# Four late experts in fp16 halves, chain chunks in finished experts' slots, parity keys on GpSimd

## The diff under test

Expert 12 joins the experts whose gate and up weights are cut into fp16 halves, so there are eight pieces of 128x512 instead of six; the fourth home is slot 4. The turns in which pieces and chunks are made shift. The chain's chunks 5 to 10 no longer reuse the staging buffers: they land in the parts of slots 1 to 5 that no late half fills, after expert 5's down product, and are read from there. The four parity-key products go from VectorE to GpSimd. The copy of the attention values' low half goes from turn 8 to turn 4, and the second centring from turn 6 to turn 10. The sums of the norm weights are taken over 48 and 24 columns instead of 32 and 16, the squares' sums of the moment before the aggregate over 160 columns instead of 48, and the ten filling products behind the aggregate are gone, with the copy of its mean.

```diff
-LATE_SPLITS = (13, 14, 15)
-LATE_HOMES = (1, 2, 3)
-PIECES_AT = {8: (0,), 9: (1,), 10: (2, 3), 11: (4, 5)}
-CHUNK_LOWS_AT = {6: (0,), 7: (1, 2), 8: (3,), 11: (4,), 13: (5, 6), 14: (7,), 17: (8, 9, 10)}
-PIECE_LOWS_AT = {9: (0, 1), 10: (2,), 11: (3,), 12: (4, 5)}
+CHUNK_ORDER = (1, 2, 0, 3, 4, 5, 6, 7, 8, 9, 10)
+CHUNK_HOMES = ((1, 2), (2, 2), (3, 2), (4, 2), (5, 0), (5, 1))
+LATE_SPLITS = (12, 13, 14, 15)
+LATE_HOMES = (1, 2, 3, 4)
+PIECES_AT = {7: (0,), 8: (1,), 9: (2, 3), 10: (4,), 11: (5, 6), 12: (7,)}
+CHUNK_LOWS_AT = {6: (1, 2), 7: (0, 3), 8: (4,), 11: (5,), 13: (6,), 14: (7,), 17: (8, 9, 10)}
+PIECE_LOWS_AT = {8: (0,), 9: (1, 2), 10: (3,), 11: (4,), 12: (5, 6), 13: (7,)}
 ROW_LOWS_AT = 14
 GROUP = 3
-GROUPS = [range(0, 2), range(2, 5), range(5, 8), range(8, 11), range(11, 13), range(13, 16)]
+GROUPS = [range(0, 2), range(2, 5), range(5, 8), range(8, 10), range(10, 12), range(12, 13), range(13, 16)]
 PS = 1024.0
-CHUNKS_AT = {6: (0, 1), 7: (2, 3), 9: (4,), 12: (5, 6), 13: (7,), 14: (8,), 15: (9,), 16: (10,)}
-CENTRE_AT = (5, 6)
-ROWS_AT = 9
-LAST_LOWS_AT = 8
+CHUNKS_AT = {5: (1, 2), 6: (0, 3), 7: (4,), 10: (5,), 12: (6,), 13: (7,), 14: (8,), 15: (9,), 16: (10,)}
+CENTRE_AT = (5, 10)
+ROWS_AT = 8
+LAST_LOWS_AT = 4
...
-NREP = 8
-MEAN_AT, SQUARE_AT, FREE_AT = 300, 352, 400
+NREP = 12
+MEAN_AT, SQUARE_AT = 300, 352
...
-            "scores.1 last_project turn.0 turn.1 aggregate fill.10 turn.2 first.0 turn.3 values.0 turn.4 turn.5 second.0 turn.6 first.1 "
+            "scores.1 last_project turn.0 turn.1 aggregate turn.2 first.0 turn.3 values.0 turn.4 turn.5 second.0 turn.6 first.1 "
...
-            return stage_chunks[:, (i - 1) % NSTAGE, :] if i else cw[:, 0, :, :].rearrange("p k c -> p (k c)")
+            if i > NSTAGE:
+                return slots[:, CHUNK_HOMES[i - NSTAGE - 1][0], CHUNK_HOMES[i - NSTAGE - 1][1] * CHUNK:(CHUNK_HOMES[i - NSTAGE - 1][1] + 1) * CHUNK]
+            return stage_chunks[:, i - 1, :] if i else cw[:, 0, :, :].rearrange("p k c -> p (k c)")
...
-                sp.wait_ge(chain_lo, i - NSTAGE + 2)
-                sp.dma_start(stage_chunks[:, i % NSTAGE, :], a["chain"][:, i * CHUNK:(i + 1) * CHUNK]).then_inc(in_chain[i % NSTAGE], 16)
+                sp.wait_ge(acc_mm, 6)
+                sp.wait_ge(chain_hi, max(NSTAGE + 1, i - NSTAGE + 2))
+                sp.dma_start(chunk_source(i + 1), a["chain"][:, i * CHUNK:(i + 1) * CHUNK]).then_inc(in_chain[i % NSTAGE], 16)
...
+            def squares_to(n):
+
+                return bank[6][:, SQUARE_AT:512 if n == 1 else SQUARE_AT + 2 * REP]
+
+            def spread(ap, n):
+
+                return ap.broadcast_to([P, 512 - SQUARE_AT if n == 1 else 2 * REP])
...
-                    pe.matmul(bank[6][:, square_at], tp[:, 0, kt:kt + 1].broadcast_to([P, P]), repeated(tp[:, 0, kt:kt + 1]), start=False, stop=False)
+                    pe.matmul(squares_to(n), tp[:, 0, kt:kt + 1].broadcast_to([P, P]), spread(tp[:, 0, kt:kt + 1], n), start=False, stop=False)
...
-            def fill(n):
-
-                pe.wait_ge(c_var, 2)
-                for _ in range(n):
-                    pe.matmul(bank[6][:, FREE_AT:512], ones16[:, :], ones16[:, 0:512 - FREE_AT], start=True, stop=True)
...
+            def keys_of(kp, par):
+
+                pool.wait_ge(k_lo, 1)
+                pool.wait_ge(acc_mm, kpar_experts)
+                pool.tensor_scalar(kpar[:, kp, :, par, :], k16[:, kp], const("parity")[:, par:par + 1], None, ALU.mult).then_inc(kpar_ready, 1)
+
             for e in range(NE + 1):
+                if e == 8:
+                    for kp in range(2):
+                        for par in range(2):
+                            keys_of(kp, par)
...
-                dve.wait_ge(chain_hi, i + 1)
+                dve.wait_ge(chain_hi, CHUNK_ORDER.index(i) + 1)
...
-                if e in (KEYS_AT + 2, KEYS_AT + 4):
-                    for par in range(2):
-                        keys_of((e - KEYS_AT - 2) // 2, par)
...
-                dve.tensor_copy(x3mean[:, :], mean)
```

More of the change, by code:

```diff
@@ L186, in chip_program @@
         rl, rm, om, oc = sb("rl", [P, NH]), sb("rm", [P, KT, NH]), sb("om", [P, KT, NH]), sb("oc", [P, KT])
-        x3mean = sb("x3mean", [P, 1])
         id64, logps = sb("id64", [P, P]), sb("logps", [P, 1])
@@ L630, in masks @@
                     pe.matmul(scores_bank(j)[:, :], identb[:, :], over(maskb[:, :]), start=True, stop=False)
-            mean_at, square_at = slice(MEAN_AT, MEAN_AT + 2 * REP), slice(SQUARE_AT, SQUARE_AT + 2 * REP)
+            mean_at = slice(MEAN_AT, MEAN_AT + 2 * REP)
+            def squares_to(n):
+                return bank[6][:, SQUARE_AT:512 if n == 1 else SQUARE_AT + 2 * REP]
+            def spread(ap, n):
+                return ap.broadcast_to([P, 512 - SQUARE_AT if n == 1 else 2 * REP])
             def moments_high(n):
@@ L648, in moments_low @@
                     for a_, b_ in ((0, 1), (1, 0)):
-                        mm = pe.matmul(bank[6][:, square_at], tp[:, a_, kt:kt + 1].broadcast_to([P, P]), repeated(tp[:, b_, kt:kt + 1]),
+                        mm = pe.matmul(squares_to(n), tp[:, a_, kt:kt + 1].broadcast_to([P, P]), spread(tp[:, b_, kt:kt + 1], n),
                                        start=False, stop=(kt == KT - 1 and b_ == 0))
@@ L919, in _ @@
                    "values": values, "x3_start": x3_start, "x3T_start": x3T_start, "own_turn": own_turn, "own_x3T": own_x3T, "own_x3": own_x3, "gates": gates,
-                   "fill": fill}
+                   "warm": lambda n: keep_warm(n, bank[7])}
             for name, args in run_order["pe"]:
@@ L1356, in centre @@
                 dve.tensor_tensor(cw[:, w, :, :], cw[:, w, :, :], over(cs[:, w, :]), ALU.subtract).then_inc(cw_ready, 1)
[L1358 to L1362, removed]
             dve.wait_ge(const_ready, 1)
@@ L1507, in last_x3, with project @@
                 split_thought(1, "in_gamma")
-            def project(n, col, ms, at, mean=bank[6][:, MEAN_AT:MEAN_AT + 1]):
+            def project(n, col, ms, at):
                 dve.wait_ge(col_mm, col)
@@ L1513, in project @@
                 dve.wait_ge(y_read, n)
-                link("dve", dve, dve.scalar_tensor_tensor(y[:, 0:ms], gsum[:, at:at + ms], mean, y[:, 0:ms], ALU.mult, ALU.add))
+                link("dve", dve, dve.scalar_tensor_tensor(y[:, 0:ms], gsum[:, at:at + ms], bank[6][:, MEAN_AT:MEAN_AT + 1], y[:, 0:ms], ALU.mult, ALU.add))
             def norm_constants():
@@ L1612, in _ @@
                    "last_lows": last_lows, "last_norm": last_norm, "last_column": last_column, "last_x3": last_x3, "x3_variance": x3_variance,
-                   "aggregate": lambda: project(1, 1, KT, HT, x3mean[:, :]), "norm_constants": norm_constants, "thought": thought, "variance": first_variance,
+                   "aggregate": lambda: project(1, 1, KT, HT), "norm_constants": norm_constants, "thought": thought, "variance": first_variance,
                    "first": lambda k: project(k + 2, 2 * k + 2, HT, 0), "activations": activations, "gelu_low": gelu_low, "second": second,
```

## The program it belongs to

```python
x = x + sparse_adjacency(ctx) @ layernorm(x)            # top 30% of ctx similarities, sigmoid, symmetrised
x = x + moe_ffn(layernorm(x))                           # 16 experts, top 4 by softmaxed router score
x = x + causal_attention(layernorm(x), ctx, 16 heads)   # Wq, Wkv_expand, Wout
x = x + latent_thought(layernorm(x))                    # below

# one expert
gate, up = gate_up[..., ::2], gate_up[..., 1::2]
glu = minimum(gate, 7) * sigmoid(1.702 * minimum(gate, 7))
out_e = ((clip(up, -7, 7) + 1) * glu) @ down_proj[e] + down_bias[e]

# latent thought: one vector for each sequence, from its last token
thought = layer_norm(x)[:, -1, :] @ agg_w + agg_b
for _ in range(4):
    thought = thought + gelu(layer_norm(thought) @ d1_w + d1_b) @ d2_w + d2_b
out = layer_norm(x + sigmoid(x @ gate_w + gate_b) * (thought @ bc_w + bc_b))
```

## Where the time went without the edit

| | us |
|---|---|
| median of 3 runs | 111.2 (111.04 to 111.57) |
| the profiled execution's own time | 111.01 |
| its span, slowest core | 108.9 (cores 107.7 to 108.9) |
| busy in the span: TensorE / VectorE / ScalarE / GpSimd | 97.8 / 85.3 / 68.7 / 24.6 |
| the chain that ended last: TensorE / ScalarE / VectorE | 65% / 12% / 12% |

### Its profile

One profiled execution on the slowest core, in us unless ns is written; L12 is line 12 of the kernel. 1 busy time (PEld: TensorE's weight loads), 2 busy tenths in 40 slices (PEclk: granted clock), 3 DMA queues, 4 the chain that ended last, 5 costly groups with the idle time before them and its releaser, 6 DMA issues.

```text
span 108.9 us, 3114 instructions; the slowest of 8 cores (107.7 to 108.9 us)
## 1 busy us (share of the span) xinstructions
PE 97.8 (90%) x1188; PEld 83.6 (77%) x1188; DVE 85.3 (78%) x311; ACT 68.7 (63%) x162; POOL 24.6 (23%) x49
## 2 busy tenths in 40 slices
PE   5799999969999999999999999998797889999900
PEld 2467953859878999999999999877186879989800
DVE  0159999836887997699699999597879959997581
ACT  4218459774799966988988779314849993213210
POOL 4005398995300022200000000040002202102420
PEclk9999999999999999999999999999759999999999
DMA  3889999999999999999403063000000000000001
GB/s 83 123 309 308 329 352 315 332 368 314 338 333 333 386 320 317 354 352 302 138 3 102 0 194 95 0 6 0 6 0 0 0 9 0 6 0 6 0 0 48
DMA packets 4991, 17.65 MB, mean 162 GB/s; under 512 B 689, under 2 KB 1074, under 8 KB 4978
## 3 DMA queue, kind: packets, MB, share of 16 engines
q1 hardware_dynamic: 4978, 17.47, 49.4%
HBM read 17.33 MB, written 0.13 MB: 160 GB/s over the span
## 4 chain that ended last, share of the span: by engine, by line
PE 65%; ACT 12%; DVE 12%; issue 5%; POOL 2%; POOLq 1%; DVEq 0%
PE bank L560 15%; PE bank L578 11%; PE bank L557 6%; PE bank L413 5%; ACT slots L1091 5%; DVE scB L1255 4%; DVE top L1251 3%; PE bank L885 2%; PE bank L770 2%; PE bank L892 2%; PE bank L575 2%; PE bank L492 2%; PE bank L786 2%; ACT slots L1100 1%; PE bank L804 1%
## 5 line engine op out<-in xcount | busy, mean ns | idle before, releaser
L560 PE MATMUL bank<-xn,slots 128*128 128x129 f32 x144 | 17.8, 276 | 0.3 <-DVE xn L1273 0.3
L560 PEld LDWEIGHTS bank<-xn,slots 128*128 128x128 f32 x144 | 16.8, 191 | 0.4 <-issue 0.4
L578 PE MATMUL bank<-h,slots 128*128 128x129 f32 x88 | 11.6, 277 | 0.0
L578 PEld LDWEIGHTS bank<-h,slots 128*128 128x128 f32 x88 | 10.5, 191 | 0.2 <-DVE h L1338 0.2
L990 ACT ACTIVATE g<-bank,gb 128x129 f32<-128x129 f32 x24 | 7.5, 362 | 3.6 <-PE bank L560 2.9
L557 PE MATMUL bank<-xh,slots 128*128 128x129 f16 x144 | 9.4, 220 | 0.2
L1162 POOL TENSOR_TENSOR slots<-slots 128x1536 f16<-128x1536 f32 x3 | 9.3, 3105 | 0.7 <-ACT slots L942 0.7
L557 PEld LDWEIGHTS bank<-xh,slots 128*128 128x128 f16 x144 | 8.6, 97 | 0.7 <-issue 0.3
L1091 ACT ACTIVATE slots<-bank,nb,osc 128x256 f32<-128x256 f32 x16 | 7.7, 569 | 1.3 <-DVE nb L1567 1.3
L1218 POOL TENSOR_TENSOR crstd<-cvar,mhalf 128x1 f32<-128x1 f32 x5 | 2.7, 549 | 23.8 <-DVE cvar L1440 13.9
L1323 DVE TENSOR_SCALAR u<-bank,ub 128x129 f32<-128x129 f32 x24 | 7.2, 344 | 0.6 <-PE bank L560 0.6
(11 more groups left out here) (343 smaller groups left out, 242.8 us busy)
## 6 DMA issues: line engine op xcount, KB each, us to landing
slots<-in_experts SPq DMA_DIRECT2D x16, 768.0 KB, 18.7
stage<-in_chain SPq DMA_DIRECT2D x10, 256.0 KB, 5.7
cw<-in_cw SPq DMA_DIRECT2D x1, 512.0 KB
pack<-in_pack SPq DMA_DIRECT2D x1, 477.0 KB, 7.0
late<-in_late SPq DMA_DIRECT2D x1, 384.0 KB, 24.0
bcw<-in_bcw SPq DMA_DIRECT2D x1, 256.0 KB, 4.3
ctx<-in_ctx SPq DMA_DIRECT2D x1, 192.5 KB, 2.4
xT<-in_xT SPq DMA_DIRECT2D x1, 129.0 KB, 2.3
```

Source lines behind the costliest of these rows:

```text
L560: mm = pe.matmul(o, w32(e, which, kt, m), x[:, kt, :], start=(kt == 0), stop=(kt == KT - 1))
L578: mm = pe.matmul(o, w32(e, 2, kt, m), h[e % RING][:, kt, :], start=False, stop=(last and m == kt == KT - 1))
```

## Expected

The prediction took TensorE to set the pace through the experts, with ScalarE's exponentials and the attention's turns leading behind them. It summed 0.42 + 0.1 + 0.1, about 0.6 us: 111.2 - 0.6 = 110.6 us, range 109.8 to 111.5.

## Timing with the edit

New time over old: 0.9877, so faster.

| | before | after |
|---|---|---|
| median | 111.36 us (111.04 to 111.57, 4 runs) | 109.85 us (109.75 to 109.99, 4 runs) |
| the profiled execution's own time, and its slowest span | 111.01, 108.9 | 109.99, 108.2 |
| first down product to the last token's column, every core | 33.05 | 32.75 |
| first exponentials to the table load, core at full clock | 10.07 | 9.85 |
| that stretch, before's two cores at half clock | 11.83, 11.10 | none |

The ratio is 0.9877, 95% interval 0.985 to 0.9904. The stretches are differences of start times in the timelines; across cores of one trace they agree to 0.03 us where nothing holds them up. In the table "core at full clock" means cores 0 and 3 to 7 before, and all eight after; the cores at half clock are 1 and 2.

The account below looks back on a forecast made before the run.

Parts of the forecast that it names:

- all three of its terms: The predicted gains: 0.42 us from expert 12 in halves, 0.1 us from the mean's copy, 0.1 us for TensorE's clock.
- Expert 12 in halves takes 0.42 us off the path: Experts' stage, TensorE: gate and up products go from 1.79 us in float32 to 1.37 us in fp16 halves.
- VectorE has no idle left, but its sum stays, as it loses the parity keys: VectorE, 55 to 58 us, busy 3.00 of 3.00: two more pieces at about 0.68 us each, four parity keys fewer.
- the last piece has 0.4 us of room: Piece 7, second in expert 13's turn: that product ended near 62.8 us before; expert 15's weights now wanted at 63.15 us.
- The ten filling products cost nothing: Attention behind the experts: the removed fill took 0.67 us, but the turn behind feeds a busy ScalarE, so counted 0.
- strongest way to slower: Without the fill the slowest core's clock stays at 0.50 longer, costing about 1.2 us, giving 111.8 us; slower had chance 0.17.
- The mean's copy gives 0.1 us: Behind the experts: removing the copy of the aggregate's mean gives about 0.1 us.
- 0.1 us for the clock: Behind the experts, where TensorE's clock falls to 0.50: wider norm sums may spare part of it, estimated 0.1 us.

## Afterwards

### Why the prediction was right in direction and too small in size

The forecast was 111.2 - 0.6 = 110.6 us, range 109.8 to 111.5. The kernel took 109.85 us, 1.2% less than before (0.9877, 0.985 to 0.9904). Faster was right. The time is within the range by only 0.05 us, and that is owed to the range's width and not to the sum: the sum was less than half of what came, and all three of its terms were mis-sized.

**The main cause.** The kernel is faster because its expert part takes less time and because TensorE's clock no longer falls to half behind the experts. Each was run alone on the kernel before, and their intervals overlap, so which is larger isn't shown.

The expert part alone (expert 12 in halves, the chunks' new homes, the shifted turns, the keys on GpSimd) gave 0.9928 (0.9894 to 0.9963), about 0.80 us. Of this 0.30 us is the experts' stretch and about 0.3 us lies outside the span.

The clock is the part that the prediction nearly left out. Widening the sums of the norm weights from 32 and 16 to 48 and 24 columns, with nothing else changed, gave 0.9942 (0.9902 to 0.9982), about 0.65 us. In the profiled executions the clock fell between 76 and 80 us on 8 of 32 cores of the four kernels with narrow sums (2, 3, 3 and 0 of eight), and on none of 32 cores of the four kernels with wide ones. Spans over 108.6 us with a mean clock under 0.985 went from 75 of 232 to 4 of 80. The kernel with 0 of eight is the changed one with its sums narrow again; its time isn't told apart from the changed kernel's, though 6 of its 32 spans were over 108.2 us at such a clock, against none. A core that falls loses 1.0 to 1.8 us (11.10 and 11.83 us from the first exponentials to the table load, instead of 10.07), and the slowest core of the kernel before had a mean clock under 0.985 in 25 of 29 executions.

Just before the fall TensorE is busy only half of the time, as it waits for the exponentials, and the sums stand right ahead of that gap. Core 2 of the kernel before, then core 0 of the kernel with wide sums alone:

```profile
77.00:78.00 1.00, 0.48 (x2) 0.10 (x1) 0.93 (x5) 0.62 (x2) 0.00 (x0) 0.91 0.00 0
78.00:79.00 1.00, 1.00 (x13) 0.29 (x12) 0.54 (x5) 0.95 (x3) 0.00 (x0) 0.50 0.07 16
...
77.00:78.00 1.00, 0.46 (x2) 0.10 (x1) 1.00 (x3) 1.00 (x3) 0.00 (x0) 1.00 0.00 0
78.00:79.00 1.00, 0.84 (x13) 0.32 (x13) 0.86 (x7) 0.57 (x2) 0.00 (x0) 1.00 0.00 0
```

The gap is the same, and so is TensorE's busy time around it: 3.97 of the 5.00 us from 75 to 80 on that core and on core 4 of the changed kernel with narrow sums, both at full clock. That wider sums hold the clock is shown by what it did; how they do it, no profile shows.

- *Expert 12 in halves takes 0.42 us off the path.* It took 0.30 us, the same on all eight cores and in each kernel with this part (33.05 to 32.75 us from the first down product to the last token's column). The gate and up products did go from 1.79 to 1.37 us, but the down product behind them grew from 0.90 to 0.95 us, and six score products instead of five now stand behind the first down product (0.06 us each).
- *VectorE has no idle left, but its sum stays, as it loses the parity keys, and the last piece has 0.4 us of room.* Right: TensorE waited for no piece. With the keys back on VectorE the experts' stretch was 32.75 us all the same, so there was more room than the busy time of 3.00 of 3.00 us (55 to 58 us) says. Work that fills an engine isn't work that someone waits for.
- *The ten filling products cost nothing, since the turn (transposes of the exponentials) behind them feeds a busy ScalarE.* Wrong by 0.22 us. On a core at full clock ScalarE was done with its exponentials 0.21 us before the turn came, and the fill of 0.67 us was in the chain. The prediction read this off the profiled core, whose clock had fallen just before and whose ScalarE was late for that reason. With the fill alone removed, the stretch went from 10.07 to 9.85 us, but three of eight cores fell to half clock behind 83 us and the time stayed (0.9986, 0.9942 to 1.003). This is the fall that the prediction named as its strongest way to slower; it cost 0.6 to 0.7 us on a core, not 1.2. The changed kernel has the squares' sums over 160 columns ahead of that gap, and none of its cores fell there in the profiled execution. That the wide squares do this was not tried alone, and with the keys on VectorE one core fell at 84 us in spite of them.
- *The mean's copy gives 0.1 us.* It gave nothing: the stretch of the exponentials is 9.85 us with the fill alone removed and the copy kept, and 9.85 us in the changed kernel, which has neither.
- *0.1 us for the clock.* This was the step that failed most: it measured about 0.65 us. The trace had the size, core 0 at full clock against cores 1 and 2, and 0.1 us for a cost of 1 us or more would need that the sums hardly help; with wide sums no core of four traces fell in that place.
- *Not foreseen:* 0.3 us less outside the span (2.10 to 1.78 us between the own time and the slowest span), in every kernel with the new expert part and the keys on GpSimd (1.78 to 1.82 us), and mostly gone with the keys back on VectorE (2.03 us). The cause isn't shown.

The parts are 0.30 us for the experts' stretch and 0.22 us for the fill on a core that keeps its clock, about 0.3 us outside the span and about 0.65 us for the clock: 1.5 us, against 1.37 us by the ratio and 1.51 us by the medians. As the 0.65 us may be 0.2 to 1.1 us, this agreement is weak evidence.

Which cores fall changes from execution to execution of the same program. By the Trainium skill ("TensorE: Matmul & The Clock Gate", section "What's actually happening") the watch on TensorE's activity runs freely and does not start anew with the kernel. The traces fit this, though they don't prove it: two of eight cores fell in one execution of the kernel before and six did not, with the same instructions in the same order and stretches equal to 0.03 us up to that point.

### What to carry to other kernels

When a kernel on eight cores is timed by its slowest core, look at the granted clock of all cores in the stage that waits most, and price a fall by its chance to hit any of eight, not by its mean. Cheap columns put right ahead of a gap (about 0.65 us here) can be worth as much as a whole expert made faster (0.30 us of its stretch). Read whether a filler is on the path from a core whose clock is whole, and don't take one out without work in its place.

### What the runs showed that was not expected

The parity keys took 335 to 349 ns each on VectorE and 1,980 ns each on GpSimd, in the mean of the four. The timeline of GpSimd, kernel after, core 4:

```profile
45.61 7.87 POOL L1212 TENSOR_SCALAR slots<-k,pack 128x512 f16<-128x512 f16 x4
```

That is 5.7 times as long (1,980 / 348) for one fp16 input and a scalar for each partition. It costs nothing here, since nobody asks for the keys before the scores at about 73 us. The Trainium skill ("GPSIMD Engine Reference", section "Engine selection") calls work with one input on GpSimd roughly line-rate; the measurement differs and decides.
